# Tiles 0 to 2 pass the front chain in a prelude three moments apart, steps look three tiles ahead, scores go out at most two moments early

**Profiler page.** How to read it: one execution, slowest core, us unless ns; L and a number is a source line. 1 busy time by engine, 2 the same in 40 slices (tenths; PEclk the granted TensorE clock), 3 DMA queues, 4 the chain that set the end, 5 groups by cost and what they waited for, 6 DMA issues and landing times.

```text
span 1062.1 us, 19785 instructions
## 1 busy us (share of the span) xinstructions
PE 891.0 (84%) x7200; PEld 658.5 (62%) x7200; DVE 659.5 (62%) x1195; ACT 584.4 (55%) x849; POOL 362.3 (34%) x632
## 2 busy tenths in 40 slices
PE   3579999888999768888874189999999999999970
PEld 1133333333333356666653189999999999999970
DVE  3476554776643657767653867676767676767623
ACT  1257787556776325555551256666666666666623
POOL 3255333544422223333410132334343434343320
PEclk9699999989999969999995579999999999999995
DMA  9122211222120100000002366666666666667415
GB/s 257 27 41 39 45 31 31 46 44 48 30 47 16 30 1 1 21 2 21 1 22 93 139 229 207 195 222 193 221 194 222 193 222 193 222 193 219 108 15 168
DMA packets 87461, 112.76 MB, mean 106 GB/s; under 512 B 57819, under 2 KB 76840, under 8 KB 78568
## 3 DMA queue, kind: packets, MB, share of 16 engines
q1 hardware_dynamic: 78568, 99.90, 30.7%
q0 software_dynamic: 8832, 12.06, 6.2%
HBM read 86.91 MB, written 12.45 MB: 94 GB/s over the span
## 4 chain that ended last, share of the span: by engine, by line
PE 71%; ACT 10%; DVE 8%; issue 5%; DMA 2%; POOL 1%; SPq 0%; ACTq 0%; DVEq 0%; POOLq 0%
PE PS L1582 12%; PE PS L1584 12%; PE PS L1583 12%; PE PS L1400 7%; PE PS L1377 4%; PE PS L1335 4%; PE PS L1372 3%; PE PS L1486 3%; ACT PF L653 3%; PE PS L1447 2%; ACT CPT L675 2%; PE PS L1496 2%; PE PS L1355 2%; PE PS L1519 2%; PE PS L1407 1%
## 5 line engine op out<-in xcount | busy, mean ns | idle before, releaser
L1582 PE MATMUL PS<-XH,WH 128*128 128x256 f32 x736 | 212.1, 288 | 1.7 <-DVE XL L1232 1.4
L1584 PE MATMUL PS<-XH,WL 128*128 128x256 f32 x736 | 210.0, 285 | 0.0
L1583 PE MATMUL PS<-XL,WH 128*128 128x256 f32 x736 | 209.9, 285 | 0.0
L653 ACT ACTIVATE PF<-PS 128x1024 f32<-128x1024 f32 x190 | 185.0, 1023 | 43.5 <-PE PS L1377 42.3
L1228 DVE TENSOR_TENSOR WL<-RAWW,WH 128x2048 fp32r<-128x2048 f32 x69 | 157.6, 2286 | 28.3 <-ACT WH L758 28.2
L1582 PEld LDWEIGHTS PS<-XH,WH 128*128 128x128 f32 x736 | 142.9, 194 | 2.3 <-DVE XL L1232 1.8
L1583 PEld LDWEIGHTS PS<-XL,WH 128*128 128x128 f32 x736 | 143.0, 194 | 0.0
L1584 PEld LDWEIGHTS PS<-XH,WL 128*128 128x128 f32 x736 | 143.0, 194 | 0.0
L758 ACT CAST WH<-RAWW 128x2048 fp32r<-128x2048 f32 x69 | 131.3, 1903 | 16.3 <-DMA RAWW<-in_experts 16.3
L769 ACT ACTIVATE SG<-PS 128x512 f32<-128x512 f32 x92 | 55.1, 598 | 117.1 <-PE PS L1584 116.2
L605 POOL DMA_INDIRECT YA<-EO,NOW x46 | 86.2, 1874 | 88.6 <-DMA YA<-EO,NOW 69.0
(11 more groups left out here) (208 smaller groups left out, 1566.0 us busy)
## 6 DMA issues: line engine op xcount, KB each, us to landing
RAWW<-in_experts SPq DMA_DIRECT2D x69, 1024.0 KB, 4.9
XD<-X SPq DMA_DIRECT2D x4, 512.0 KB, 2.9
YA<-X SPq DMA_DIRECT2D x4, 512.0 KB, 5.3
X<-YA SPq DMA_DIRECT2D x4, 512.0 KB, 5.5
out<-X SPq DMA_DIRECT2D x4, 512.0 KB, 2.9
X<-in_x SPq DMA_DIRECT2D x1, 1024.0 KB, 8.0
X<-in_x SPq DMA_DIRECT2D x1, 768.0 KB, 6.2
XR<-XD,NOW POOLq DMA_INDIRECT x46, 4.4
```

Of the source, the lines that this page charges most:

```text
L653: act.activation(PF[:, n % GSLOTS], ps_s[:, n % GBANKS].rearrange("p e n -> p (e n)"), ACT.Exp, scale=SCALE).then_inc(s_gexp, 1)
L1582: pe.matmul(into, hs, hm, start=start, stop=False, skip_group_check=True)
L1583: pe.matmul(into, hs, lm, start=False, stop=False, skip_group_check=True)
L1584: return pe.matmul(into, ls, hm, start=False, stop=stop, skip_group_check=True)
```

**Timings so far.**

| what | value |
|---|---|
| time, median of 3 runs (lowest to highest) | 1066.21 us (1064.55 to 1067.55) |
| the profiled execution's own time | 1063.98 us |
| its span | 1062.1 us |
| mean granted TensorE clock | 0.931 of full speed |
| TensorE matmul busy | 891.0 us (84%) |
| VectorE busy | 659.5 us (62%) |
| ScalarE busy | 584.4 us (55%) |
| GpSimd busy | 362.3 us (34%) |

**Reference program.**

```python
x = x + global_latent_attn(rmsnorm(x, norm1_w), ...)   # layer 0: causal, 16 heads of 16, 4 key/value heads, rope, qk norm
x = x + local_gqa_attn(rmsnorm(x, norm2_w), ...)       # layer 1: the same shapes, window of 64
x = layernorm(input + x)
...                                                    # cross-attention with 77 keys, layernorm
...                                                    # 8 experts, top 2, layernorm
```

**Change tried.** AHEAD goes from 2 to 3. The front chain is cut into ten numbered stages, and a table for each stage says in which moment which tile has it. For tiles 0 to 2 stage i of tile t lies in moment 3 t + i, in a prelude of 12 moments, where step 0 begins; tile 2's last four stages fall into step 0. Later tiles have their stages in the eighths of step t - 3, stages 8 and 9 in the first two eighths of step t - 2. Scores of a half go out no earlier than two moments ahead of the half's own moment. Each layer has its own scratch for the square sum, with a wait of a tile's square sum on that of the tile before.

```diff
-AHEAD, AFTER, LOCAL = 2, 1, 3
-EIGHTHS = 8
+AHEAD, AFTER, LOCAL = 3, 1, 3
+EIGHTHS, STAGES, APART = 8, 10, 3
+PRELUDE = APART * (AHEAD - 1) + STAGES // 2 + 1
...
-MOMENTS, HALF_MOMENT, SCORES = [], {}, {}
-for s in range(-AHEAD, LAST_STEP + 1):
+MOMENTS, HALF_MOMENT, SCORES, EIGHTH = [(-1, None, None)] * PRELUDE, {}, {}, {}
+for s in range(LAST_STEP + 1):
...
+    EIGHTH.update({(s, k): begin + m for m, k in eighth_at.items()})
     for h in own:
-        ahead = HALF_MOMENT[h - GBANKS] if h >= GBANKS else HALF_MOMENT[0]
+        ahead = max(HALF_MOMENT.get(h - GBANKS, 0), HALF_MOMENT[h] - 2)
         SCORES.setdefault(max(ahead, begin + EIGHTHS // 2) if s >= NT else ahead, []).append(h)
...
+def front_moment(t, stage):
+    return APART * t + stage if t < AHEAD else EIGHTH[t - AHEAD + stage // EIGHTHS, stage % EIGHTHS]
+
+FRONT = [{front_moment(t, stage): t for t in range(NT)} for stage in range(STAGES)]
...
-        SQX = eb("SQX", [P, D])
+        SQX = eb("SQX", [P, 2, D])
...
+                if t:
+                    dve.wait_ge(s_ssq[l], t)
...
@@ VectorE (the other engines in the same way) @@
-                if k == 0 and is_tile(s + AHEAD - 1):
-                    split(0, s + AHEAD - 1)
-                if k == 1 and is_tile(s + AHEAD):
-                    if s + AHEAD in (2, 8):
-                        dve.wait_ge(s_load[2 + (s + AHEAD == 8)], 16)
-                    rows_out(0, s + AHEAD)
-                    square_sum(0, s + AHEAD)
+                if m in FRONT[8]:
+                    split(0, FRONT[8][m])
+                if m in FRONT[1]:
+                    if FRONT[1][m] in (2, 8):
+                        dve.wait_ge(s_load[2 + (FRONT[1][m] == 8)], 16)
+                    rows_out(0, FRONT[1][m])
+                    square_sum(0, FRONT[1][m])
...
-                if k == 4 and is_tile(s + AHEAD):
-                    rotate(0, s + AHEAD)
+                if m in FRONT[4]:
+                    rotate(0, FRONT[4][m])
...
@@ the stages of the other engines @@
 0 rows0_turn (TensorE)   2 row_variance (GpSimd), project (TensorE)   3 raw_out (ScalarE)
 4 rotate_pairs (GpSimd)   5 head_guesses (ScalarE)   6 head_roots (GpSimd)
 9 lower_queries (GpSimd), turn_stacks (SyncE)
```

More of the change, by code:

```diff
@@ L428, in turn_stacks @@
                 sp.dma_start(QT[l][:, :, ring_of(t)], stack_of(QS, l, t), transpose=True).then_inc(s_stacks[l][t % 2], 16)
-            for s, _, k in MOMENTS:
-                if k == 1 and is_tile(s + AHEAD - 1):
-                    turn_stacks(0, s + AHEAD - 1)
+            for m, (s, _, k) in enumerate(MOMENTS):
+                if m in FRONT[9]:
+                    turn_stacks(0, FRONT[9][m])
                 if k == 7 and is_tile(s - AFTER - 1):
@@ L527, in both_residuals @@
                 pool.tensor_tensor(X[:, t, :], X[:, t, :], X1[:, t % 2, :], ALU.add).then_inc(s_x0a, 1)
[L529 to L533, removed]
+            for m, (s, _, k) in enumerate(MOMENTS):
+                if m in FRONT[9]:
+                    lower_queries(0, FRONT[9][m])
+                if m in FRONT[2]:
+                    row_variance(0, FRONT[2][m])
                 if k == 2 and is_tile(s - AFTER - 1):
@@ L537, in _ @@
                     head_roots(1, s - AFTER - 1)
-                if k == 4 and is_tile(s + AHEAD):
-                    rotate_pairs(0, s + AHEAD)
-                if k == 6 and is_tile(s + AHEAD):
-                    head_roots(0, s + AHEAD)
+                if m in FRONT[4]:
+                    rotate_pairs(0, FRONT[4][m])
+                if m in FRONT[6]:
+                    head_roots(0, FRONT[6][m])
                 if k == 6 and is_tile(s - AFTER):
@@ L657, in _ @@
             act.wait_ge(s_const, 1)
-            for s, half, k in MOMENTS:
+            for m, (s, half, k) in enumerate(MOMENTS):
                 if half is not None:
@@ L662, in _ @@
                     raw_out(1, s - AFTER - 1)
-                if k == 3 and is_tile(s + AHEAD):
-                    raw_out(0, s + AHEAD)
+                if m in FRONT[3]:
+                    raw_out(0, FRONT[3][m])
                 if k == 3 and is_tile(s - AFTER - 1):
                     head_guesses(1, s - AFTER - 1)
-                if k == 5 and is_tile(s + AHEAD):
-                    head_guesses(0, s + AHEAD)
+                if m in FRONT[5]:
+                    head_guesses(0, FRONT[5][m])
             def probs_out(t, o):
@@ L847, in square_sum @@
                 rows = X1[:, t % 2, :] if l else X[:, t, :]
+                if t:
+                    dve.wait_ge(s_ssq[l], t)
                 if t >= 2:
                     dve.wait_ge(s_eps2[l], t - 1)
-                dve.tensor_tensor_reduce(SQX[:], rows, rows, 1.0, 0.0, ALU.mult, ALU.add, ssq[:, l, t:t + 1]).then_inc(s_ssq[l], 1)
+                dve.tensor_tensor_reduce(SQX[:, l], rows, rows, 1.0, 0.0, ALU.mult, ALU.add, ssq[:, l, t:t + 1]).then_inc(s_ssq[l], 1)
             def rotate(l, t):
@@ L1419, in _ @@
                     project(1, s - AFTER - 1)
[L1420 to L1423, removed]
+                if m in FRONT[0]:
+                    rows0_turn(FRONT[0][m])
+                if m in FRONT[2]:
+                    project(0, FRONT[2][m])
                 if k == 2 and is_tile(s - AFTER):
```

**Outcome.**

| what | before | after |
|---|---|---|
| time, median | 1065.91 us | 1050.63 us |
| lowest to highest (4 runs each) | 1064.55 to 1067.55 us | 1048.79 to 1051.61 us |
| the profiled execution's own time | 1063.98 us | 1051.61 us |
| its span | 1062.1 us | 1049.8 us |

A second set of runs gave 1050.94 against 1063.67 us, 0.9873 (0.9851 to 0.9894).

What follows compares the result with a forecast made beforehand. At the start of attention program order binds, no engine being the limit. Tile 0's output 4 to 5 us sooner and perhaps 1 us from steps 1 and 2 were summed as 1066 - 5 = 1061 us, between 1053 and 1067.

Steps and rivals of the forecast that it cites:

- an earlier output of tile 0 in layer 0: Start of attention: tile 0's values would start at 36 to 38 us against 42.11, its output 4 to 5 us sooner.
- steps 1 and 2: Early in attention: tile 2's stacks, early too, may give 1 us more.
- the lookahead in the full steps: From 77 to 190 us, TensorE busy 107.43 of 113.00 us: lookahead moves work without removing any, counted as nothing.
- the second batch's start: Where the second batch starts in attention: nothing was counted for it.
- early scores held TensorE: Start of attention: half 2's scores hold TensorE until tile 1's queries land at 35.02, so tile 0's values start at 42.11.
- The tight prelude: Start, VectorE: tile 1's copy goes ahead of tile 0's rotation; tile 0's scores were estimated to start about 3 us later.
- The feared case: Start: tile 0's split waits say 8 us behind tiles 1 and 2, giving 1069 us; chance of slower 0.13.

**Why the change gave three times what was predicted.**

The forecast was 5 us: 4 to 5 from an earlier output of tile 0 in layer 0 (the point where VectorE normalises it), 1 from steps 1 and 2, and nothing from the lookahead in the full steps or from the second batch's start. The direction and the place were right. Three terms failed: the first output came 8.07 us sooner, the third tile of lookahead took 1.9 us out of the full steps, and the second batch's start gave 1.9 us.

**The main cause** is that TensorE no longer issues tile 1's scores ahead of tile 0's remaining work. (A unit of scores is done in two halves; halves 0 and 1 are tile 0's, halves 2 and 3 tile 1's first.) With the scores of two halves of 190 moved behind that work, and nothing else changed, the old kernel took 1054.44 us against 1063.67; the whole change took 1050.94 us in the same runs. Those two halves are 9.2 of 12.7 us. With the new scores rule alone, everything else as before, the kernel took 1055.37 us against 1064.08; with the change complete but the old rule put back, 1058.65 against 1064.08.

**The wait was found, and the way from it to the values was misread.** The prediction said that early scores held TensorE until tile 1's queries landed at 35.02 us, while the exponentials of tile 0 were long ready. The first half is right. The second is wrong: only half 0's exponentials were done (27.02 us); half 1's, which the values need as well, ran at 40.49. ScalarE's list has the copy of the next tile's projection ahead of them, and that projection was stuck on TensorE behind the held scores. So the wait of 6.53 us passed through two engines' lists: late projection (36.82), late copy (39.78), late exponentials (40.49), late values (42.11). The misreading cost the forecast little in this place: it put the values at 36 to 38 us, and they started at 35.37. In every kernel that was run, tile 0's values start 3.4 to 5.3 us after the start of the projection that stands ahead of them: 36.82 to 42.11 before, 31.18 to 35.37 in the changed kernel, 31.08 to 35.10 with the rule alone, 34.10 to 39.39 with the old rule put back. What moves the projection moves the values. The Trainium skill, in "TensorE: Matmul & The Clock Gate", section "The mechanism", states that matmuls start and end strictly in program order. The trace agrees: tile 2's transpose ran at 26.83 us with the rule alone, and in the kernel before at 35.56, right behind the held scores.

**The tight prelude was overrated.** The prediction began with VectorE's order: tile 1's copy behind tile 0's split. The new order moves that copy from 20.43 to 14.16 us, and delays tile 0's scores by 2.3 us, near the 3 that were forecast. But with the old serial prelude and the new rule the values start at 35.10, no later than the 35.37 of the whole change. What the prelude brings is best read from two kernels that differ in it alone but for the scratch of the square sum, both with the new rule and two tiles of lookahead: at tile 3's output the one with the tight prelude leads the kernel before by 7.75 us, the one with the serial prelude by 6.67. That is 1.1 us, 0.2 of it from an earlier first input; the times, 1052.63 and 1055.37 us, point the same way, and their intervals overlap.

**The term for the first output was too small.** The prediction put the values at 36 to 38 us and the output 4 to 5 us sooner; the values started at 35.37, 6.7 us sooner, and the output came 8.07 us sooner (6.84 in a second execution, whose first input came 1.4 us later). It priced the work by the rows of before, a projection at 2.93 us. In the changed kernel tile 3's projection took 2.37 us, and from the values' start to the output's normalising it took 2.86 us instead of 4.19 (the values themselves 1.06 instead of 1.93), the granted clock reading 1.00 from 30 to 45 us where the same work had stood at 0.50 before. That is 1.9 us of the miss. It is not the main cause: with the rule alone, the clock at 0.69 and 0.63 from 30 to 40 us, the projection took 2.19 us and the values 1.94, and the output still came 7.08 us sooner.

**"The lookahead moves work without removing any, and I count nothing for it"** failed. It removes none from the program, but it takes one front chain out of the steps that TensorE fills and puts it into the idle start. From the normalising of layer 0's tile 11 to that of its tile 13, two tiles of lookahead took 42.46 us, three 40.61, four 38.32. So the third tile is worth 1.9 us in this stretch, and the prediction had 0. The times of whole kernels are too close to show it: two tiles took 1052.63 us, four 1053.06, both against 1064.08. A fourth gains about as much again there (2.3 us) and loses more at the start, where its first output is 4.2 us later.

**"Nothing for the second batch's start"** failed too. From layer 0's tile 7 to its tile 10 the lead of the changed kernel over the one before, read where a tile's output is normalised, grew by 1.9 us. Of this 0.7 us appears in layer 1's tile 4, in every kernel with the full scores rule, and in neither of those that keep the old rule there. Another 1.0 us, between tiles 9 and 10, came in every kernel run, also with the old rule put back (0.85 us; 2.5 with two tiles of lookahead); the granted clock from 180 to 240 us was 0.91 before and 0.94 or more in the others, which fits, but no run changes the clock alone, so this part is argued and not shown.

**The 1 us counted for steps 1 and 2 was luck.** The lead grew by 0.9 us from tile 0's output to tile 2's, but not for the reason given, tile 2's early stacks: with the new scores rule alone, and with two tiles of lookahead, where tile 2's stacks are not early, it grew by the same 0.9 us.

The trace's sum is 8.1 + 0.9 + 1.9 + 1.9 = 12.8 us, beside 12.74 read at the end of attention and 12.3 between the spans. The full steps from 91 to 138 us take the same time in both kernels to 0.01 us, as the prediction had it for the steps that TensorE fills. The feared case, tile 0's split held for 8 us, did not come: its last part started 2.6 us later, at 22.23 against 19.62.

**What to carry to other kernels.**

In static lists like these, work issued early can cost what stands behind it: look for an early instruction whose input is last to land, and follow what it holds through the lists of the other engines, not only on its own. To find what made an instruction late, read what the releasing engine did just before, not only when the oldest input was ready. Lookahead is worth something even where the total work is the same, if it takes work from a stretch that one engine fills to one where that engine is idle; here the third tile cost nothing at the start (the first output came 7.93 us sooner than before with two tiles, 8.07 with three), the fourth 4.2 us. Before a microsecond between two traces is put down to an edit, compare when each got its first input and what clock it was granted.

**What the runs showed of the hardware.**

The granted clock in the records is no guide to the rate in the first 25 us. The column reads 1.00 from 20 to 25 us before, and 0.50 in the kernel with the rule alone; the projection in that stretch took 2.93 us in both, against 1.56 or less later at 1.00. The Trainium skill, in "TensorE: Matmul & The Clock Gate", section "What's actually happening", has the throttled state as the default that activity releases, which fits the durations and not that column.

Behind the long gap that follows, the column doesn't tell the rate either. After 6.07 us of idling the changed kernel's granted clock reads 1.00 from 30 to 35 us, and after 6.06 us 0.61 in its second execution, but the scores take 0.61 us in both (0.39 later on), and the projection 2.37 and 2.23 us. The head norms of the two, 38.23 and 39.46 us, differ by the later first input of the second.

Further on the column and the durations agree, and there the clock can differ behind like work. In the changed kernel and in the one with two tiles of lookahead TensorE's rows are the same from 57.8 us on, 0.15 us apart, up to a gap of 2.25 us; then the projection takes 1.46 us in the first, with 1.00 granted from 65 to 70 us, and 2.44 in the second, with 0.66:

```profile
65.15 1.46 PE L1346 MATMUL PS<-W,XT 128*128 128x384 f32 x4
```

```profile
65.30 2.44 PE L1346 MATMUL PS<-W,XT 128*128 128x384 f32 x4
```

Differences of a microsecond at such a place need more than one trace.
